# Stored comparison matrices for the attention passes and the last edge pass of a four-layer graph network

## Chip, cores and metric

One core of one Trainium2 chip. The metric is the device time of one execution in microseconds. The engines are TensorE (PE; its weight loads are PEld), VectorE (DVE), ScalarE (ACT), GpSimd (POOL) and SyncE (SP, here an issuer of DMAs).

## The reference

Node features x (12500 x 64) go through four blocks, each of the form x = x + layer(relu(layernorm(x))). The edges (212500, sorted by destination, self loops among them) are the same in all four: 

```python
# 0: scores per head from h and Wh, a softmax over all nodes, messages h[src] * attn[src]
out = elu(segment_sum(msg, dst).reshape(n, -1) @ weight)
# 1: edge MLP, summed by the source node
msg = relu(concat([x[row], x[col]]) @ W.T + b); agg = segment_sum(msg, row)
# 2: three attention convolutions (8, 8 and 1 heads)
e = leaky_relu(alpha_src[src] + alpha_dst[dst], 0.2); m = segment_max(e, dst)
ex = exp(e - m[dst]); s = segment_sum(ex, dst)
out = segment_sum((ex / s[dst]) * h[src], dst)
# 3: edge MLP with 32 edge attributes, mean by the receiver
h = relu(relu(concat([x[sender], edge_attr]) @ W1a + b1a) @ W1b + b1b); sums = segment_sum(h @ W1c + b1c, receiver)
```

## The kernel before

Nodes are padded to 98 tiles of 128 (7 chunks of 14), edges to 1664 tiles of 128: 104 groups (NG) of 16 tiles (GT), a group being 4 quads of 4 tiles (QT). The phases run one after another with a barrier between them; in each, every engine has a program of its own and they meet in semaphores. `Tally.at(it, n)` is the count that stands for the n-th event of turn `it`.

The opening is two phases. `b0a` takes the layernorm of a chunk (`LayerNormChunk`, L2431 to L2453: mean, centring and variance on VectorE, square and root on ScalarE) and then, pair of tiles by pair, transposes h (L2381), copies it (L2405, ScalarE), multiplies it by Wh (L2393) and forms the scores on VectorE (product L1772, sum L1774). ScalarE and VectorE do the norm of chunk j ahead of the pairs of chunk j - 1. Ahead of the last chunk's pairs VectorE tests whether the destinations are in order (L1779 to L1783). `b0b` does the softmax over nodes (L1818 to L1836) and builds the table of layer 0: TensorE (L1862), a product (L1844) and a sum over four heads (L1849), both on VectorE.

A pass over the edges visits all 1664 tiles. For each tile GpSimd issues one indirect DMA that fetches 128 rows of a node table (`gather`, L112, called at L1283). An "equal" matrix of 128 x 128 says which edges of a tile have the same key; TensorE multiplies it with the messages (L1319), which leaves the sum of its segment in every row. The results go to HBM (L1326 to L1334) and a later phase picks the row of each node. The first pass `e0` also stores each equal matrix as bf16 in `equal_d` (L519). The later passes over the destinations, `eg1` to `eg3` (attention) and `e3` (attributes), are made by `edge_pass` (L1162), which builds the matrices anew: SP loads values and row numbers (L1269, L1271; for `e3` the attributes at L1265), VectorE casts the keys (L1288), TensorE spreads each tile's keys over the columns (L1306, four transposes a quad), VectorE compares (L1296).

Attention goes by groups in three stages, new, mid and old, with four gather buffers and turns of four groups. For mid: 48 small matmuls spread the destination's term (L1376) with a bf16 copy of the equal matrix (L1470, ScalarE), VectorE adds and forms the score (L1418, L1420), a transpose (L1380), two scans that find the segment's maximum (L1426, L1428), a transpose back (L1384), difference (L1433), exponent on ScalarE (L1458), copy of the maximum (L1460) and of the weights (L1440), and the message (L1443), a product over 128 x 2048. For old: the sums.

The last pass goes by quads, one quad between steps: spread, transpose of the attributes (L1340), first product (L1348, L1349), second (L1356, L1358), sum. It has one buffer each for the first and second product, and at the end of each turn of four groups it is drained. GpSimd's gathers wait for the row numbers and for the sums that set their buffer free.

Two pieces of the schedule that the change touches:

```python
e.wait_ge(summed.sem, summed.at(it, (k + 1) * QUADS - U + t // QT))
gather(e, got[k][:, t, :], table[:, :], rows[k][:, t, 1:2]).then_inc(gathered[k].sem, 16)
```

At the start of a pass GpSimd and ScalarE issue small primes (L1275, L1531), tiny DMAs that set the semaphores of the buffers going. In the attention passes the load of row numbers into buffer k waits for that buffer's prime, in `e3` it does not.

## Time and profile before

| | us |
|---|---|
| median of 3 runs | 16291.71 (16290.06 to 16293.24) |
| profiled execution | 16290.92 |
| its span, first to last instruction | 16289.2 |
| mean granted clock of TensorE | 0.721 |
| PE busy | 10195.6 (63%) |
| DVE busy | 7687.6 (47%) |
| ACT busy | 5296.7 (33%) |
| POOL busy | 10917.5 (67%) |
| DMA | 1693.45 MB, 104 GB/s |

Busy shares are means over the whole span. The time of a DMA issue on GpSimd that the profile calls "issue" is not busy time.

### The profile page before, as it was taken

What the parts mean: (1) busy time and instruction counts of PE and PEld (TensorE: products, weight loads), DVE (VectorE), ACT (ScalarE), POOL (GpSimd) and SP (SyncE); (2) the same over time, 40 slices, a digit from 0 to 9 for tenths busy, and PEclk for the clock granted to TensorE, in tenths of its full rate; (3) what the DMA queues carried; (4) which work ended last, traced back from release to release, by engine and by line L of the source; (5) the groups of instructions that cost most, each with busy time, mean ns of one, the idle gap of its engine ahead of it and who ended that gap; (6) DMA issues with size and microseconds to landing.
All of it is one profiled execution on the core that took longest, in us unless ns stands there. A gap on an engine that the chain in (4) does not pass through costs nothing. (4 is left out here: it accounts for less than half of the span.)

```text
span 16289.2 us, 279764 instructions
## 1 busy us (share of the span) xinstructions
PE 10195.6 (63%) x78780; PEld 8993.9 (55%) x78780; DVE 7687.6 (47%) x27108; ACT 5296.7 (33%) x13270; POOL 10917.5 (67%) x11305
## 2 busy tenths in 40 slices
PE   6555541777776984555542555552566665888886
PEld 4455541555556974555542555551555554777775
DVE  6555553787774544444445444445333335222223
ACT  2555541677763321222221222220111112222221
POOL 2777767677773017777767777776777774777773
PEclk9777765898888985666665666665555555999996
DMA  4444441222223542444432444442222221333331
GB/s 141 149 149 147 148 124 50 97 96 93 93 93 116 183 140 67 119 120 119 118 106 64 121 119 120 120 120 50 55 58 58 59 57 47 115 119 120 121 121 49
DMA packets 823924, 1693.45 MB, mean 104 GB/s; under 512 B 372690, under 2 KB 451873, under 8 KB 782429
## 3 DMA queue, kind: packets, MB, share of 16 engines
q0 software_dynamic: 361472, 581.36, 15.3%
q1 hardware_dynamic: 354189, 525.12, 10.5%
q10 hardware_dynamic: 107776, 582.40, 9.2%
q14 instruction: 416, 3.41, 0.1%
q8 instruction: 71, 1.16, 0.0%
HBM read 853.53 MB, written 863.86 MB: 105 GB/s over the span
## 5 line engine op out<-in xcount | busy, mean ns | idle before, releaser
L112 POOL DMA_INDIRECT eg_got<-gat_table,eg_rows x4992 | 4730.4, 948 | 1542.5 <-issue 1513.3
L112 POOL DMA_INDIRECT e_got<-table,e_rows x3328 | 3154.8, 948 | 1028.3 <-issue 1006.8
L1319 PE MATMUL eg_ps_sum<-eg_got,eg_equal 128*128 128x136 f32 (+1 forms) x9984 | 2240.0, 396 | 894.6 <-DVE eg_got L1443 893.8
L1319 PEld LDWEIGHTS eg_ps_sum<-eg_got,eg_equal 128*128 128x128 f32 x9984 | 2051.9, 298 | 1004.5 <-issue 966.3
L1296 DVE TENSOR_TENSOR eg_equal<-eg_ps_key,eg_key 128x512 f32<-128x512 f32 x1248 | 863.0, 692 | 2426.2 <-PE eg_ps_key L1306 2414.1
L117 POOL DMA_INDIRECT sorted_rows<-sort_rows,sort_dest x1664 | 1617.1, 972 | 530.5 <-issue 478.2
L1326 ACT ACTIVATE eg_outs<-eg_ps_sum 128x544 f32<-128x544 f32 (+1 forms) x1248 | 655.6, 544 | 2614.4 <-PE eg_ps_sum L1319 2604.3
L1306 PE MATMUL eg_ps_key<-ident,eg_key 128*128 128x128 f32 x4992 | 1167.5, 380 | 190.0 <-DVE eg_key L1288 189.6
L1306 PEld LDWEIGHTS eg_ps_key<-ident,eg_key 128*128 128x128 f32 x4992 | 956.6, 212 | 193.4 <-DVE eg_key L1288 191.6
L567 PE MATMUL e_ps_sum<-e_got,e_equal 128*128 128x64 f32 x3328 | 632.2, 353 | 669.9 <-DMA e_got<-table,e_rows 669.9
L567 PEld LDWEIGHTS e_ps_sum<-e_got,e_equal 128*128 128x128 f32 x3328 | 590.2, 266 | 688.8 <-DMA e_got<-table,e_rows 374.0
L1380 PE MATMUL eg_small<-ident,eg_score 128*128 128x128 f32 (+1 forms) x312 | 136.8, 438 | 1217.3 <-DVE eg_score L1420 1217.3
L449 DVE TENSOR_SCALAR e_hot<-iota_free,e_part_f 128x128 bf16<-128x128 bf16 x4992 | 875.3, 279 | 0.0
L951 PE MATMUL sort_ps_look<-sort_table,sort_hot_t 128*128 128x128 f32 x3328 | 828.1, 333 | 11.1 <-ACT sort_hot_t L974 0.2
L1527 DVE TENSOR_SCALAR e_got<-e_ps_second 128x512 f32<-128x512 f32 x416 | 287.8, 692 | 1126.4 <-PE e_ps_second L1358 1124.3
L969 ACT ACTIVATE sort_dist<-sort_ps_hi,iota_part 128x128 f32<-128x128 f32 x1664 | 611.9, 368 | 484.5 <-PE sort_ps_bc L925 449.5
L1380 PEld LDWEIGHTS eg_small<-ident,eg_score 128*128 128x128 f32 (+1 forms) x312 | 46.7, 150 | 1244.3 <-DVE eg_score L1420 1244.3
L443 DVE TENSOR_TENSOR e_equal<-e_ps_key,e_key 128x512 f32<-128x512 f32 x416 | 286.5, 689 | 940.1 <-PE e_ps_key L557 939.2
L870 DVE TENSOR_SCALAR sort_hot<-iota_free,sort_num 128x128 bf16<-128x128 bf16 x3328 | 730.2, 276 | 0.0
L496 ACT ACTIVATE e_dist<-iota_free,e_part_f 128x128 bf16<-128x128 bf16 x1664 | 528.1, 389 | 559.5 <-DVE e_part_f L437 381.9
L974 ACT ACTIVATE sort_hot_t<-sort_dist,sort_one 128x128 f32<-128x128 f32 x1664 | 664.0, 399 | 4.6 <-issue 0.5
L1458 ACT ACTIVATE eg_got<-eg_diff 128x128 f32<-128x128 f32 (+1 forms) x312 | 88.3, 283 | 1770.6 <-DVE eg_diff L1433 1770.6
(520 smaller groups left out, 24466.8 us busy)
## 6 DMA issues: line engine op xcount, KB each, us to landing
gat_out<-eg_outs ACTq DMA_DIRECT2D x208, 1152.0 KB
out<-e_outs ACTq DMA_DIRECT2D x208, 512.0 KB
out<-e_outs ACTq DMA_DIRECT2D x104, 1024.0 KB
values_q<-e_zeros_b SPq DMA_DIRECT2D x104, 768.0 KB
sort_value<-values_q SPq DMA_DIRECT2D x104, 768.0 KB
eg_got<-gat_table,eg_rows POOLq DMA_INDIRECT x4992
gat_out<-eg_outs ACTq DMA_DIRECT2D x104, 528.0 KB
e_rows<-sorted_rows SPq DMA_DIRECT2D x104, 520.0 KB, 4.3
```

What stands on the lines that cost most here:

```text
L112: return e.indirect_dma_start(out, None, table, bass.IndirectOffsetOnAxis(ap=index, axis=0), **kw)
L117: return e.indirect_dma_start(table, bass.IndirectOffsetOnAxis(ap=index, axis=0), rows, None, **kw)
L449: last_i = e.tensor_scalar(hot[q % 2][:, a, end, i, :], self.iota_free[:, :], part_f[k % 2][:, a, end, t:t + 1], None, ALU.is_equal)
L567: last_i = e.matmul(ps_sum[q % 2][:, i, 0:D], equal[k % 2][:, t, :], got[k][:, t, :], start=True, stop=True)
L870: last = e.tensor_scalar(hot[s % 2][:, a, :], self.iota_free[:, :], num[k][:, a, t:t + 1], None, ALU.is_equal)
L951: e.matmul(ps_look[s % 2][:, 0:P], hot_t[s % 2][:, :], table[s % 2][:, :], start=True, stop=True).then_inc(looked.sem, 1)
L969: e.activation(dist[s % 2][:, :], ps_hi[s % 2][:, 0:P], ACT.Abs, scale=-1.0, bias=self.iota_part[:, :]).then_inc(bc_seen.sem, 1)
L974: e.activation(hot_t[s % 2][:, :], dist[s % 2][:, :], ACT.Relu, scale=-1.0, bias=one[:, :]).then_inc(hotted_t.sem, 1)
L1296: e.tensor_tensor(equal[k % NE][:, tiles, :], ps_key[q % 2][:, :, :], over(key[buf(k)][:, tiles], P), ALU.is_equal).then_inc(equaled.sem, 1)
L1306: last_i = e.transpose(ps_key[q % 2][:, i, :], key[buf(k)][:, t:t + 1].to_broadcast([P, P]), self.ident[:, :])
L1319: last_i = e.matmul(ps_sum[q % 2][:, i, 0:FG], equal[k % NE][:, t, :], got[k][:, t, :], start=True, stop=True)
L1326: e.activation(outs[k % 2][:, tiles, 0:FG], ps_sum[q % 2][:, :, 0:FG], ACT.Copy).then_inc(copied.sem, 1)
```

## The change

`edge_pass` becomes two functions, and neither spreads nor compares keys any more: both load the bf16 matrices of the first pass from `equal_d` by SP (512 KB a group), and ScalarE converts each quad to f32 (`act_equal`).

- `gat_pass`: turns of eight groups with eight row and gather buffers, four stages (new, a, b, old) instead of three, so that score and message of a group are a stage apart. The 48 small matmuls use the loaded bf16 matrix itself.
- `attr_pass`: two buffers each for the attribute transpose, the first and second product; the steps stand two quads apart and are no longer drained at a turn's end. Row numbers are loaded first, after the prime of their buffer, then attributes, then the matrix.
- `b0a`: norm split into parts (`centre`, `variance`, `scale` on VectorE; `square`, `square_root` on ScalarE) that stand between the pairs of the chunk before; four buffers for products, and the sum of a pair after the next pair's product.
- `b0b`: VectorE does the products alone; GpSimd adds the four heads in three additions a pair, with four product buffers.

```diff
-    def edge_pass(self, name, kind, table, out, last, values=None, heads=1, ch=D, weights=None):
+    def gat_pass(self, name, table, out, last, values, heads, ch):
...
+        rows = [ph.sb(f"rows{k}", [P, GT, 2], I32) for k in G8]
+        value = [ph.sb(f"value{k}", [P, GT, HEADS]) for k in G4]
+        got = [ph.sb(f"got{k}", [P, GT, FG]) for k in G8]
+        equal_b = [ph.sb(f"equal_b{k}", [P, GT, P], BF16) for k in G4]
+        equal = [ph.sb(f"equal{k}", [P, QT, P]) for k in G4]
...
+        def sync(e):
+            with e.Fori(0, turns_of_8) as it:
+                for k in G8:
+                    g = bass.ds(it * n8 + k, 1)
+                    e.wait_ge(cuts.sem, cuts.at(it, 5 * (k - 3)))
+                    e.dma_start(value[k % 4][:, :, :], values_v[g, :, :, :].rearrange("g p t c -> (g p) t c")).then_inc(loaded[k].sem, 16)
+                    e.wait_ge(gathered[k].sem, gathered[k].at(it, 0))
+                    e.dma_start(rows[k][:, :, :], source[g, :, :, :].rearrange("g p t c -> (g p) t c")).then_inc(loaded[k].sem, 16)
+                    e.wait_ge(equaled.sem, equaled.at(it, quad(k - 3, 0)))
+                    e.dma_start(equal_b[k % 4][:, :, :], equal_v[g, :, :, :].rearrange("g p t c -> (g p) t c")).then_inc(brought[k % 4].sem, 16)
+        def gpsimd(e):
+            for k in G8:
+                e.dma_start(ph.prime(), self.ident[0:16, 0:1]).then_inc(gathered[k].sem, 16)
...
+        def pe_stage(e, it, new, a, b, old):
+            if b is not None:
+                e.wait_ge(topped.sem, topped.at(it, b + 1))
+                e.transpose(small[b % 4][:, 3, :], top[:, :], self.ident[:, :]).then_inc(top_up.sem, 1)
+            if old is not None:
+                pe_sum(e, it, old, 0)
+            if a is not None:
+                e.wait_ge(cuts.sem, cuts.at(it, 5 * a + 5))
+                e.wait_ge(brought[a % 4].sem, brought[a % 4].at(it, 1 + a // 4))
+                e.wait_ge(key_down.sem, key_down.at(it, a + 1))
+                for t in range(GT):
+                    for c in range(3):
+                        last_i = e.matmul(small[a % 4][:, 1, t * heads:(t + 1) * heads], equal_b[a % 4][:, t, :],
+                                          cut[a % 2][:, c, t, :], start=c == 0, stop=c == 2)
+                last_i.then_inc(filled.sem, 1)
+            if old is not None:
+                pe_sum(e, it, old, 1)
+                pe_sum(e, it, old, 2)
+            if a is not None:
+                e.wait_ge(scores.sem, scores.at(it, 2 * a + 2))
+                e.transpose(small[a % 4][0:W, 2, :], score[a % 2][:, :, :].rearrange("p t h -> p (t h)"),
+                            self.ident[:, :]).then_inc(score_up.sem, 1)
+            if old is not None:
+                pe_sum(e, it, old, 3)
+            if new is not None:
+                e.wait_ge(repeated.sem, repeated.at(it, new + 1))
+                e.wait_ge(message.sem, message.at(it, new - 3))
+                e.transpose(small[new % 4][0:W, 0, :], key_rep[new % 2][:, :, :].rearrange("p t h -> p (t h)"),
+                            self.ident[:, :]).then_inc(key_up.sem, 1)
...
+            if b is not None:
+                e.wait_ge(top_up.sem, top_up.at(it, b + 1))
+                e.wait_ge(exped.sem, exped.at(it, b))
+                e.tensor_tensor(diff[:, :, :], score[b % 2][:, :, :], by_tile(small[b % 4][:, 3, 0:W]), ALU.subtract).then_inc(less.sem, 1)
+            if a is not None:
+                e.wait_ge(masked.sem, masked.at(it, 2 * a + 1))
+                e.tensor_scalar(mask[0:W, 1:P], mask[0:W, 1:P], -1.0, BIG, ALU.add, ALU.mult).then_inc(masked.sem, 1)
+                e.wait_ge(filled.sem, filled.at(it, a + 1))
+                e.wait_ge(gathered[a % n8].sem, gathered[a % n8].at(it, 1 + a // n8))
+                e.tensor_tensor(plus[:, :, :], by_tile(small[a % 4][:, 1, 0:W]), got[a % n8][:, :, HF:FG], ALU.add).then_inc(scores.sem, 1)
+                e.wait_ge(scores.sem, scores.at(it, 2 * a + 1))
+                e.scalar_tensor_tensor(score[a % 2][:, :, :], plus[:, :, :], 0.2, plus[:, :, :], ALU.mult, ALU.max).then_inc(scores.sem, 1)
+            if b is not None:
+                rows_b, weight = got[b % n8], by_tile(small[b % 4][:, 1, 0:W])
+                e.wait_ge(exped.sem, exped.at(it, b + 1))
+                e.wait_ge(m_kept.sem, m_kept.at(it, b + 1))
+                e.tensor_copy(weight, rows_b[:, :, HF:FG]).then_inc(weighed.sem, 1)
+                e.wait_ge(weighed.sem, weighed.at(it, b + 1))
+                hs = by_head(rows_b[:, :, 0:HF], heads)
+                e.tensor_tensor(hs, hs, over(weight, ch), ALU.mult).then_inc(message.sem, 1)
+            if a is not None:
+                e.wait_ge(score_up.sem, score_up.at(it, a + 1))
+                e.wait_ge(masked.sem, masked.at(it, 2 * a + 2))
+                e.wait_ge(top_up.sem, top_up.at(it, a))
+                e.tensor_tensor_scan(run[0:W, :], mask[0:W, 0:P], small[a % 4][0:W, 2, :], 0.0, ALU.add, ALU.max).then_inc(ran.sem, 1)
+                e.wait_ge(ran.sem, ran.at(it, a + 1))
+                e.tensor_tensor_scan(top[0:W, ::-1], mask[0:W, P:0:-1], run[0:W, ::-1], 0.0, ALU.add, ALU.max).then_inc(topped.sem, 1)
...
+        def act_equal(e, it, q):
+            k, i = divmod(q, QUADS)
+            e.wait_ge(brought[k % 4].sem, brought[k % 4].at(it, 1 + k // 4))
+            e.wait_ge(summed.sem, summed.at(it, q - 3))
+            e.activation(equal[q % 4][:, :, :], equal_b[k % 4][:, tiles_of(i), :], ACT.Copy).then_inc(equaled.sem, 1)
+        def act_stage(e, it, new, a, b, old):
+            if old is not None:
+                act_copy(e, it, old, 0)
+            if b is not None:
+                e.wait_ge(less.sem, less.at(it, b + 1))
+                e.activation(got[b % n8][:, :, HF:FG], diff[:, :, :], ACT.Exp).then_inc(exped.sem, 1)
+                e.wait_ge(stored[b % 2].sem, stored[b % 2].at(it, b // 2))
+                e.activation(outs[b % 2][:, :, FG:FO], by_tile(small[b % 4][:, 3, 0:W]), ACT.Copy).then_inc(m_kept.sem, 1)
+            for i in range(QUADS):
+                if (old if i < 2 else b) is not None:
+                    act_equal(e, it, quad(b - 1 if old is None else old, i + 2))
+                if old is not None and i + 1 < QUADS:
+                    act_copy(e, it, old, i + 1)
+            if old is not None:
+                act_store(e, it, old)
+            if new is not None:
+                e.wait_ge(key_up.sem, key_up.at(it, new + 1))
+                e.wait_ge(masked.sem, masked.at(it, 2 * (new - 1)))
+                e.activation(key_t[new % 2][0:W, :], small[new % 4][0:W, 0, :], ACT.Copy).then_inc(key_down.sem, 1)
...
+            stage(e, 0, 0, None, None, None)
+            stage(e, 0, 1, 0, None, None)
+            stage(e, 0, 2, 1, 0, None)
+            with e.Fori(0, turns_of_8 - 1) as it:
+                for k in G8:
+                    stage(e, it, k + 3, k + 2, k + 1, k)
...
+    def attr_pass(self, name, table, out, last, weights):
...
+            e.wait_ge(self.attr_copied, 16)
             with e.Fori(0, TURNS) as it:
                 for k in G4:
-                    g = bass.ds(it * len(G4) + k, 1)
-                    if attr:
-                        e.wait_ge(first.sem, first.at(it, (k + 1) * QUADS - U))
-                        e.dma_start(attrs[k][:, :, :], attrs_v[g, :, :, :].rearrange("g p t c -> (g p) t c")).then_inc(loaded[k].sem, 16)
-                        e.wait_ge(equaled.sem, equaled.at(it, (k + 1) * QUADS - U))
-                    else:
-                        e.wait_ge(cuts.sem, cuts.at(it, 5 * (k + 1 - n4)))
-                        e.dma_start(value[k][:, :, :], values_v[g, :, :, :].rearrange("g p t c -> (g p) t c")).then_inc(loaded[k].sem, 16)
-                        e.wait_ge(gathered[k].sem, gathered[k].at(it, 0))
+                    g = bass.ds(it * n4 + k, 1)
+                    e.wait_ge(gathered[k].sem, gathered[k].at(it, 0))
                     e.dma_start(rows[k][:, :, :], source[g, :, :, :].rearrange("g p t c -> (g p) t c")).then_inc(loaded[k].sem, 16)
+                    e.wait_ge(first.sem, first.at(it, (k + 1) * QUADS - U))
+                    e.dma_start(attrs[k][:, :, :], attrs_v[g, :, :, :].rearrange("g p t c -> (g p) t c")).then_inc(brought[k].sem, 16)
+                    e.wait_ge(equaled.sem, equaled.at(it, (k + 1) * QUADS - U))
+                    e.dma_start(equal_b[k][:, :, :], equal_v[g, :, :, :].rearrange("g p t c -> (g p) t c")).then_inc(brought[k].sem, 16)
...
+        def behind(e, *parts):
+            reach = 2 * (len(parts) - 1)
+            def step(it, q, end=None):
+                for i, part in enumerate(parts):
+                    mine = q + reach - 2 * i
+                    if mine >= 0 and (end is None or mine < end):
+                        part(e, it, mine)
+            for q in range(-reach, 0):
+                step(0, q)
             with e.Fori(0, TURNS - 1) as it:
-                for k in G4:
-                    stage(e, it, k + 2, k + 1, k)
-            for k in G4:
-                left = [g if g < n4 else None for g in (k + 2, k + 1, k)]
-                stage(e, TURNS - 1, *left)
+                for q in range(U):
+                    step(it, q)
+            for q in range(U):
+                step(TURNS - 1, q, U)
...
+            behind(e, pe_attr, pe_first, pe_second, pe_sum)
+            behind(e, act_attr, act_relu, act_equal, act_copy)
...
+        lin_a = ChunkLinear(self, ph, "lin_a", h, wh[:, :, :].rearrange("d h e -> d (h e)"), H0 * D, 1, norm.ready, bufs=(2, 4), keep=h_t)
...
+        def products(e, j, some):
+            for b, ts in list(lin_a.batches(j))[some]:
+                e.wait_ge(lin_a.made, b + 1)
+                if b >= 4:
+                    e.wait_ge(scored, b - 3)
+                hb = h[:, ts, :].unsqueeze(2).to_broadcast([P, 2, H0, D])
+                e.tensor_tensor(prod_a[b % 4][:, :, :, :], lin_a.ps_o[b % 4][:, :, :].rearrange("p t (h e) -> p t h e", h=H0),
+                                hb, ALU.mult).then_inc(lin_a.out, 1)
+                if b:
+                    scores(e, b - 1)
+        def scores(e, b):
+            e.wait_ge(lin_a.out, b + 1)
+            e.reduce_sum(score[:, 2 * b:2 * b + 2, :], prod_a[b % 4][:, :, :, :], axis=AX.X).then_inc(scored, 1)
...
+            norm.vector(e, 0)
+            for j in range(n_chunks):
+                if j + 1 < n_chunks:
+                    e.wait_ge(x_in[j + 1], 16)
+                    norm.centre(e, j + 1)
+                    products(e, j, slice(0, 2))
+                    norm.variance(e, j + 1)
+                    products(e, j, slice(2, 4))
+                    norm.scale(e, j + 1)
+                    products(e, j, slice(4, None))
                 else:
                     in_order(e)
-                if j:
-                    lin_a.vector(e, j - 1, scores)
+                    products(e, j, slice(0, None))
+            scores(e, PAIRS - 1)
...
+            norm.scalar(e, 0)
+            for j in range(n_chunks):
+                if j + 1 < n_chunks:
+                    norm.square(e, j + 1)
+                lin_a.scalar(e, j, slice(0, 4))
+                if j + 1 < n_chunks:
+                    norm.square_root(e, j + 1)
+                lin_a.scalar(e, j, slice(4, None))
...
+            for b in range(PAIRS + 2):
+                if b < PAIRS:
+                    e.wait_ge(read, b + 1)
+                    if b >= 2:
+                        e.wait_ge(second, b - 1)
+                    e.tensor_tensor(part[b % 2][:, 0], prod_b[b % 4][:, :, 0, :], prod_b[b % 4][:, :, 1, :], ALU.add).then_inc(first, 1)
+                if 1 <= b < PAIRS + 1:
+                    e.wait_ge(first, b)
+                    if b >= 3:
+                        e.wait_ge(summed, b - 2)
+                    e.tensor_tensor(part[(b - 1) % 2][:, 1], part[(b - 1) % 2][:, 0], prod_b[(b - 1) % 4][:, :, 2, :], ALU.add).then_inc(second, 1)
+                if b >= 2:
+                    e.wait_ge(second, b - 1)
+                    e.tensor_tensor(y[:, 2 * b - 4:2 * b - 2, :], part[b % 2][:, 1], prod_b[(b - 2) % 4][:, :, 3, :], ALU.add).then_inc(summed, 1)
...
-                    e.reduce_sum(y[:, ts, :], prod_b[(b - 1) % 2][:, :, :, :].rearrange("p t h e -> p t e h"),
-                                 axis=AX.X).then_inc(summed, 1)
+            for b in range(PAIRS):
+                ts = slice(2 * b, 2 * b + 2)
+                e.wait_ge(made, b + 1)
+                if b >= 4:
+                    e.wait_ge(summed, b - 3)
+                e.tensor_tensor(prod_b[b % 4][:, :, :, :], ps_o[b % 4][:, :, :].rearrange("p t (h e) -> p t h e", h=H0),
+                                over(att[:, ts, :], D), ALU.mult).then_inc(read, 1)
```

## Rows read from the trace of the kernel before

**Rows 1.** Windows: stretch, us, busy PE, PEld, DVE, ACT, POOL (instructions), clock, DMA, GB/s.
```profile
600.00:800.00 200.00, 106.28 (x800) 98.97 (x799) 109.59 (x555) 111.98 (x279) 151.52 (x160) 0.72 0.45 148
7000.00:7200.00 200.00, 119.06 (x989) 110.90 (x990) 87.35 (x198) 47.24 (x80) 151.27 (x160) 0.65 0.41 120
12000.00:12200.00 200.00, 124.03 (x988) 113.30 (x988) 69.17 (x200) 38.32 (x80) 151.52 (x160) 0.52 0.25 58
14600.00:14800.00 200.00, 175.55 (x1346) 156.12 (x1346) 55.32 (x89) 56.66 (x119) 151.28 (x160) 0.97 0.38 115
```

**Rows 2.** Groups of GpSimd by line: first, first attention and last pass (mean in ns).
```profile
L112 POOL DMA_INDIRECT e_got<-table,e_rows x1664 | 1581.3, 950 | 517.8 <-issue 505.9 <-DMA e_rows<-pairs_d 10.7 <-PE e_ps_sum L567 1.2
...
L112 POOL DMA_INDIRECT eg_got<-gat_table,eg_rows x1664 | 1577.0, 948 | 514.2 <-issue 506.1 <-DMA eg_rows<-pairs_d 7.3 <-PE eg_ps_sum L1319 0.9
...
L112 POOL DMA_INDIRECT e_got<-table,e_rows x1664 | 1573.5, 946 | 510.6 <-issue 500.9 <-PE e_ps_sum L1319 6.1 <-DMA e_rows<-pairs_d 3.5
```

**Rows 3.** Costliest groups of the page: comparisons of all three attention passes.
```profile
L1296 DVE TENSOR_TENSOR eg_equal<-eg_ps_key,eg_key 128x512 f32<-128x512 f32 x1248 | 863.0, 692 | 2426.2 <-PE eg_ps_key L1306 2414.1
```

**Rows 4.** Timeline, start of the first attention pass: start, us, engine, [idle before].
```profile
6343.41 0.35 SPq L1271 DMA_DIRECT2D eg_rows<-pairs_d  x1
...
6347.18 1.04 POOL L112 DMA_INDIRECT eg_got<-gat_table,eg_rows  x1 [7.26 <-DMA eg_rows<-pairs_d]
```

**Rows 5.** Timeline, all engines, end of the first attention pass.
```profile
8435.36 0.29 DVE L1418 TENSOR_TENSOR eg_diff<-eg_small,eg_got 128x128 f32<-128x128 f32 x1 [8.94 <-DMA eg_got<-gat_table,eg_rows]
...
8438.33 3.65 PE L1319 MATMUL eg_ps_sum<-eg_got,eg_equal 128*128 128x136 f32 x16
8438.36 0.62 ACT L1326 ACTIVATE eg_outs<-eg_ps_sum 128x544 f32<-128x544 f32 x1 [10.49 <-PE eg_ps_sum L1319]
...
8438.90 0.31 ACT L1458 ACTIVATE eg_got<-eg_diff 128x128 f32<-128x128 f32 x1
...
8439.80 2.29 DVE L1443 TENSOR_TENSOR eg_got<-eg_got,eg_small 128x2048 f32<-128x2048 f32 x1
```

**Rows 6.** Timeline of GpSimd, start of the last pass.
```profile
13849.15 2.05 POOL L1275 DMA_DIRECT2D e_prime<-ident  x4 [133.29 <-POOLq L105]
13854.74 1.04 POOL L112 DMA_INDIRECT e_got<-table,e_rows  x1 [3.54 <-DMA e_rows<-pairs_d]
```

**Rows 7.** Timeline of TensorE, end of the last pass.
```profile
15943.48 0.27 PE L1348 MATMUL e_ps_first<-ident,e_got 128*128 128x128 f32 x1
...
15944.91 0.38 PE L1356 MATMUL e_ps_second<-w_b_rows,w_one_rows 3*128 3x512 bf16 x1
...
15946.22 1.06 PE L1319 MATMUL e_ps_sum<-e_got,e_equal 128*128 128x128 f32 x8
15947.11 0.60 PE L1306 MATMUL e_ps_key<-ident,e_key 128*128 128x128 f32 x4
...
15947.66 0.27 PE L1348 MATMUL e_ps_first<-ident,e_got 128*128 128x128 f32 x1
```

**Rows 8.** Timelines of ScalarE and TensorE in the first opening phase.
```profile
64.44 0.95 ACT L2451 ACTIVATE feat<-feat 128x896 f32<-128x896 f32 x1 [7.23 <-DVE feat L2438]
...
66.87 0.63 ACT L2405 ACTIVATE b0t_h_t<-b0a_lin_a_ps_t 64x256 f32<-64x256 f32 x2
...
67.29 2.07 PE L2393 MATMUL b0a_lin_a_ps_o<-b0a_wh,b0t_h_t 64*128 64x256 f32 x4 [5.79 <-ACT b0t_h_t L2405]
...
162.84 2.04 PE L2393 MATMUL b0a_lin_a_ps_o<-b0a_wh,b0t_h_t 64*128 64x256 f32 x4 [2.53 <-DVE feat L1774]
```

**Rows 9.** Groups by line and shape, second opening phase.
```profile
L1862 PE MATMUL b0b_ps_o<-b0b_wo,b0t_h_t 64*128 64x256 f32 x196 | 84.0, 632 | 4.8 <-DMA b0b_wo<-in_L_gnn_weight 4.8
...
L1818 POOL TENSOR_SCALAR_AFFINE_SELECT b0b_att<-feat 128x392 f32<-128x392 f32 x1 | 1.2, 1248 | 14.9 <-POOLq L105 14.9
```

**Rows 10.** Timelines of TensorE and VectorE, end of the second opening phase.
```profile
257.73 5.32 PE L1862 MATMUL b0b_ps_o<-b0b_wo,b0t_h_t 64*128 64x256 f32 x12
...
266.64 1.99 DVE L1849 TENSOR_REDUCE feat<-b0b_prod 128x128 f32<-128x512 f32 x2
```

568 lines of the change are left out of this document (233 added, 335 removed).

## Prediction

> **What bounds the kernel now.** I read the windows first, then the groups of the page by engine and pass, then the timelines at the two ends of a pass, and last the opening stage. The windows [rows 1] set 200 us of four passes over the edges side by side: the first pass, the first and third attention pass, the last pass. Look at how little they have in common: VectorE is busy for 109.59, 87.35, 69.17 and 55.32 us, TensorE for 106 to 176, the DMA moves 148, 120, 58 and 115 GB/s, the granted clock is 0.72, 0.65, 0.52 and 0.97. And yet each window holds exactly 160 gathers. GpSimd's groups [rows 2] say why: 1664 gathers a pass, 950, 948 and 946 ns each, and nearly all the time between them is "issue", GpSimd waiting for nothing that the profile shows. Busy time, issue and the small waits divided by 1664 (leaving out the first wait for row numbers) give 1255.0 ns in the first pass (1581.3 + 505.9 + 1.2 us), 1252.3 in the first attention pass (1577.0 + 506.1 + 0.9 = 2084.0 us) and 1250.4 in the last (1573.5 + 500.9 + 6.1 = 2080.5 us). A group of 16 tiles takes 20.0 us for that reason alone. The other engines follow.
>
> **The change part by part.** The sum is made against the profiled execution, 16290.9 us (span 16289.2), which is 0.8 below the median of 16291.7.
>
> *Steady state of the three attention passes and the last pass.* Removed: the key spreads on TensorE, VectorE's comparisons (863.0 us in the attention passes [rows 3], 0.69 us a quad, 2.8 us a group) and a conversion. Added: a 512 KB load and four conversions on ScalarE a group. Per 20.0 us VectorE goes from 8.7 us (87.35 / 10 [rows 1]) to 5.9. ScalarE has 4.7, loses one conversion of a whole group and gains four of a quad; the conversion of bf16 to f32 isn't in the trace, and at 0.62 us, the copy of a quad of sums [rows 5], even with nothing subtracted ScalarE stands at 7.2. TensorE has 11.9 us at clock 0.65 and loses 16 transposes. In the last pass TensorE takes 4.18 us a quad, 0.55 of it for the spread's four transposes and one of the attributes [rows 7]; without the four 3.74 stay, 15.0 a group. None reaches 20.0, so all this work lay beside the gathers and its removal buys **0**; nor does it help that the last pass is no longer drained each turn, since its gathers wait 6.1 us in all for sums [rows 2]. Each wait put on SP's queue (values, row numbers, equal matrices, in that order) stands ahead of the next group's row numbers; the matrix of a group waits until that of four groups before is converted, which leaves the row numbers more than one group, 20 us, ahead of their gathers. If that cover went, GpSimd would wait. The load adds 0.52 MB / 20.0 us = 26 GB/s: 146, 84 and 141 GB/s, no more than the 148 that the first pass carries. Bounds for the gather rate: the first pass's 1255.0 ns (+2.7 ns x 1664 = +4.5 us per attention pass, 4.6 x 1664 = +7.7 in the last) and the last pass's 1250.4 (-1.9 x 1664 = -3.2 per attention pass, 0 in the last). I take 0, since the first and third attention pass fit the same 160 gathers at 120 and 58 GB/s.
>
> By the Trainium skill, DMA: Bandwidth & Descriptors, section SWDGE vs HWDGE vs iDMA, GpSimd writes the descriptors of its gathers into rings in SBUF, and VectorE can lock it out during its 2-port modes, so that less work on VectorE would mean faster gathers. The trace agrees at most within the 946 to 950 ns of [rows 2]; by the rule the sum would go to the lower bound.
>
> *The ends of an attention pass.* GpSimd opens with four small primes and the first row load waits for the first of them. The first gather, at 6347.18, follows the primes' end after 7.26 us [rows 4]; they take 2.05 [rows 6], so they began at 6337.9, and the load went out 5.5 us later, at 6343.41 [rows 4]. Eight primes instead of four cost 2.06 us more if the wait lasts to the last of them, nothing if to its own: 0 to +2, I take +0.8. At the end, the last rows have landed at T = 8435.36 (the scores), and the last message ends at 8439.80 + 2.29 = T + 6.7 [rows 5]. With four stages the message of the group before stands on VectorE between scores and scans, and the exponent of the last group behind a copy of sums on ScalarE: scores 0.7, weight copy 0.3, older message 2.3, scans 0.9 make T + 4.2; then a transpose (0.4), a quad's sums (3.65 / 2 = 1.8) and the copy (0.62) make T + 7.0; from the exponent's start to the message's end it took 3.2 us (8438.90 to 8442.09 [rows 5]): T + 10.2 to 10.4 with small gaps. So +3.7; bounds +2 (the copy isn't late) to +7 (two sums ahead). Start and drain: +4.5 a pass, **+13.5** for three, +6 to +27.
>
> *The ends of the last pass.* Row numbers were loaded at once: first gather 13854.74, 5.6 us after the primes began [rows 6]. Now they wait for the prime, as in [rows 4]: 5.5 until the load goes out and 3.8 until the gather, 9.3 us: +3.7. In the drain TensorE is dense: a quad's first step takes 1.43, its second 1.31, its sums 0.89 [rows 7]. In the old pipeline the steps stand one quad apart: when the last group has landed, 4 first steps, 5 second, 6 sums and 2 spreads with attributes (0.55) are open, 18.7 us; two quads apart it is 4, 6 and 8 without spreads, 20.7: +2.0 (0 to +2.5). Together **+5.7**, 0 to +8 where the prime lands earlier.
>
> *The opening, first half.* ScalarE's copy that TensorE waits for goes out at 66.87, behind the square of the next chunk's norm (64.44 + 0.95 = 65.39) and its root; TensorE stalls 5.79 us at 67.29 [rows 8]. The change puts four copies ahead of the root, but not ahead of the square, and the square still waits for the centring that VectorE does after the products of the chunk before. So the copy can go at 65.4 instead of 66.87: 1.45 us at six places (the first chunk and five boundaries), and the 2.53 us stall at the order test [rows 8] goes with four PSUM buffers: **-11.2**. Bounds: -7 (two of the places covered by something else) and -33 (5.79 whole at five boundaries, 2.53 and 1.45).
>
> *The opening, second half.* VectorE's product and sum over heads end at 266.64 + 1.99 = 268.63 [rows 10]; TensorE is itself busy with 84.0 us in 196 matmuls, 1.71 us a pair [rows 9], and ends at 257.73 + 5.32 = 263.05. With the sum on GpSimd TensorE becomes late next: 263.05, one product 0.69, three additions. An addition on GpSimd isn't in the trace. Its nearest row is the selection over 392 columns, 1.25 us [rows 9], 0.41 us for 128: end at 265.0, **-3.5**. Upper bound: two inputs at twice that, 2.45 us a pair and 49 pairs from about 184, ends near 304, +36; GpSimd takes over from 0.57 us an addition (1.71 / 3). Lower bound: additions at nothing, -5.
>
> The Trainium skill, GPSIMD Engine Reference, section 4.1, gives an elementwise operation on a tile to VectorE and calls GpSimd about twice as slow for two inputs. Against VectorE's 0.29 us for 128 columns [rows 5] that is an estimate of 0.57 us an addition, by which this half ends even. No run here shows it.
>
> Sum: 0 + 13.5 + 5.7 - 11.2 - 3.5 = +4.5; 16290.9 + 4.5 + 0.8 = **16296 us**.
>
> **The rivals.** *Naive overlap:* all the first half's stalls go, -33 instead of -11.2: 16274. For it: TensorE is the densest engine there; against it: the centring behind the products. *GpSimd's rate moves with DMA load:* +4.5 x 3 + 7.7 = +21: 16317. For it: 1255.0 ns in the busiest pass; against: equal rates at 58 and 120 GB/s. *Gathers at their floor:* -3.2 x 3: 16286; this is also where the rule of the first citation leads. *It takes out what it says:* if VectorE's 863.0 us or TensorE's spreads were on the path, the time would fall by hundreds of us, to some 15400; the 160 gathers per window speak against it. *Slower:* in the last pass TensorE would need 15.0 us of 20.0, with gaps, instead of being nearly dense, and rows with gaps show clocks of 0.72 and 0.65 [rows 1] where the dense pass has 0.97. The attention passes have such clocks with room to spare; the last pass hasn't. It decides below 0.97 x 15.0 / 20.0 = 0.73: at 0.70, 20.8 us a group, +0.8 x 104 = +83: 16379. Against it: a TensorE that is late is dense again. *Additions too slow:* up to +39 on the forecast, 16335.
>
> **How the numbers follow.** Forecast 0.52, naive overlap 0.10, rate with load 0.11, floor 0.10, on the path 0.03, clock 0.07, additions 0.04, a stage or wait that I didn't see, slower, 0.03. The range from 16270 to 16322 takes in the first four cases with the bounds of the ends; 0.17 is left out. About 0.2% (33 us) is what a measurement of this kernel can tell from no change. The first four cases lie within it (0.83), and a part of the additions (0.02); faster 0.04 (the path and a corner of the overlap), slower 0.11 (clock, the rest of the additions, the unseen).
>
> **What would show it.** Right: 160 gathers in 200 us in every pass with VectorE down by some 28 us of 200 in the attention passes; the same means of 946 to 950 ns; the first gather of the last pass later by 3.7 us; the last message of an attention pass some 10 us after its scores; stalls of about 4.3 us at the chunk boundaries; the second half's last sum near 265. Wrong: waits of GpSimd for row numbers or sums within a pass, a clock under 0.73 in the last one, or gathers off 945 to 951 ns.

## The result and the profile after

The changed kernel takes 16318.2 us in the median against 16293.4 for the kernel before, 24.8 us more. The ratio is 1.0015 with a 95% interval of [1.0009, 1.0020]: slower, within the 0.2% that the text ahead called no change. Some executions, of the kernel before too (and those of `e5_start`, `h1_half_before` and `h3_load` below), lie about 820 us higher, in the records all of it in one phase without gathers (922 us, or 1747 with TensorE granted 0.50, its lower level), and their totals are left out of all medians, ratios and differences. The forecast was 16296, range 16270 to 16322. The profiled execution took 16302.0 us, the least of the changed kernel, with a span of 16300.3, which is 11.1 more than the span before. The account below explains these 11.1 us; the other 14 of the 24.8 can't be read from a trace.

The steady state first: windows of the first pass, the first and third attention pass and the last pass in the profile after (stretch, us, busy PE, PEld, DVE, ACT, POOL with instructions, clock, DMA, GB/s), against [rows 1].

```profile
600.00:800.00 200.00, 110.36 (x799) 103.02 (x798) 111.57 (x560) 112.70 (x280) 151.23 (x161) 0.71 0.45 149
7000.00:7200.00 200.00, 104.47 (x830) 92.39 (x830) 57.89 (x160) 52.07 (x110) 151.34 (x160) 0.50 0.47 145
12000.00:12200.00 200.00, 93.04 (x847) 86.45 (x845) 39.92 (x163) 42.84 (x112) 151.23 (x161) 0.50 0.33 85
14600.00:14800.00 200.00, 162.29 (x1197) 144.86 (x1198) 27.66 (x40) 75.90 (x160) 151.23 (x161) 0.91 0.46 146
```

VectorE lost 29 us of 200 in the attention passes and half its work in the last one, TensorE 13 to 31 us, the DMA rose to 145, 85 and 146 GB/s (worked out: 146, 84 and 141). And the windows hold 160 or 161 gathers, as before. TensorE's granted clock fell, from 0.65 to 0.50 (the lower level, 1.2 GHz, throughout) in the first attention pass and from 0.97 to 0.91 in the last, and that cost nothing within these passes: no gather waited more than 0.3 us for sums. The groups of GpSimd in the first, first attention and last pass, against [rows 2]:

```profile
L113 POOL DMA_INDIRECT e_got<-table,e_rows x1664 | 1577.9, 948 | 517.8 <-issue 503.9 <-DMA e_rows<-pairs_d 10.9 <-PE e_ps_sum L568 3.0
...
L113 POOL DMA_INDIRECT eg_got<-gat_table,eg_rows x1664 | 1580.9, 950 | 516.1 <-issue 506.8 <-DMA eg_rows<-pairs_d 9.3
...
L113 POOL DMA_INDIRECT e_got<-table,e_rows x1664 | 1570.2, 944 | 514.5 <-issue 499.5 <-DMA e_rows<-pairs_d 7.6 <-PE e_ps_sum L1523 7.3
```

Means of 948, 950 and 944 ns instead of 950, 948 and 946: two of them within what unchanged passes differ from profile to profile, the middle one a little slower, which comes back below. So the time went at the ends. Starts and ends of GpSimd's bursts in the two timelines give the account (us; a start runs from the last small gather of the phase before to the first gather of the pass, an end from the pass's last gather to the first transfer of the phase after):

| stretch | before | after | difference | forecast |
|---|---|---|---|---|
| opening, to the first gather | 291.9 | 277.1 | -14.8 | -14.7 |
| end of the first pass | 44.8 | 37.0 | -7.8 | none |
| starts of the attention passes | 13.7, 13.9, 13.4 | 17.6, 16.6, 17.6 | +10.7 | +2.4 |
| the passes | 2084.0, 2083.6, 2083.8 | 2087.7, 2087.2, 2078.4 | +2.0 | 0 |
| their ends | 70.4, 69.4, 61.6 | 76.6, 77.6, 67.2 | +19.9 | +11.1 |
| start of the last pass | 138.9 | 143.0 | +4.1 | +3.7 |
| last pass | 2080.5 | 2077.0 | -3.5 | 0 |
| its end | 50.0 | 53.8 | +3.8 | +2.0 |
| all else | | | -3.3 | 0 |

The sum is the 11.1 us between the spans. Of "all else" the first pass has -3.6 and the scatters of the sort -4.0, in code that the change doesn't touch.

Start of the first attention pass after, timeline (start, us, engine, [idle before]), against [rows 4]:

```profile
6307.49 3.95 POOL L1245 DMA_DIRECT2D eg_prime<-ident  x8 [4.34 <-POOLq L106]
...
6314.75 0.35 SPq L1239 DMA_DIRECT2D eg_rows<-pairs_d  x1
...
6320.74 1.02 POOL L113 DMA_INDIRECT eg_got<-gat_table,eg_rows  x1 [9.30 <-DMA eg_rows<-pairs_d]
```

Eight primes take 3.95 us, the row load goes out 7.26 us after they began (5.5 before) and the gather follows it after 5.99 (3.77 before); loads of 512 KB now stand among the loads of the first groups. That they slow the row load is borne out in part by `h3_load` below, where the old passes carry such loads too: its gathers follow after 5.7, 5.4 and 3.6 us. In the other two passes the row load goes out 2.5 and 1.8 us later than before, and the gather follows 0.1 and 2.5 us later.

End of the same pass, all engines, against [rows 5]:

```profile
8411.92 0.29 DVE L1327 TENSOR_TENSOR eg_plus<-eg_small,eg_got 128x128 f32<-128x128 f32 x1 [16.14 <-DMA eg_got<-gat_table,eg_rows]
...
8412.78 2.29 DVE L1337 TENSOR_TENSOR eg_got<-eg_got,eg_small 128x2048 f32<-128x2048 f32 x1
...
8418.23 0.62 ACT L1350 ACTIVATE eg_outs<-eg_ps_sum 128x544 f32<-128x544 f32 x1 [2.17 <-PE eg_ps_sum L1261]
8418.75 0.30 ACT L1371 ACTIVATE eg_got<-eg_diff 128x128 f32<-128x128 f32 x1
8420.44 0.28 ACT L1373 ACTIVATE eg_outs<-eg_small 128x128 f32<-128x128 f32 x1 [1.39 <-DMA gat_last<-eg_outs]
...
8421.15 2.29 DVE L1337 TENSOR_TENSOR eg_got<-eg_got,eg_small 128x2048 f32<-128x2048 f32 x1
...
8426.51 1.17 PE L1261 MATMUL eg_ps_sum<-eg_got,eg_equal 128*128 128x136 f32 x8 [0.35 <-ACT eg_equal L1364]
...
8430.55 0.62 ACT L1350 ACTIVATE eg_outs<-eg_ps_sum 128x544 f32<-128x544 f32 x1 [0.41 <-PE eg_ps_sum L1261]
```

With T = 8411.92, the older message stands where it was forecast (8412.78), the exponent behind a copy of sums (8418.23) too. But the copy of the maximum, which the weights wait for, then waits 1.39 us for a store of the group that used its buffer, and the last message ends at T + 11.5 instead of T + 10.3. The last copy of sums starts at T + 18.6, 7.1 us after that message, with 72 matmuls of sums, nine quads, behind T. Before, it was 56 matmuls, seven quads, and the last copy of sums started at T + 11.4, 4.6 us after its message:

```profile
8446.72 0.62 ACT L1326 ACTIVATE eg_outs<-eg_ps_sum 128x544 f32<-128x544 f32 x1 [0.30 <-PE eg_ps_sum L1319]
```

Start of the last pass, against [rows 6]. The wait for the prime is there, but shorter than forecast (3.1 us instead of 5.5 from the primes to the load), and the row load takes 6.6 us to its gather, longer than forecast (3.8):

```profile
13853.07 2.05 POOL L1480 DMA_DIRECT2D e_prime<-ident  x4 [133.32 <-POOLq L106]
13856.14 0.36 SPq L1472 DMA_DIRECT2D e_rows<-pairs_d  x1
...
13862.75 1.03 POOL L113 DMA_INDIRECT e_got<-table,e_rows  x1 [7.63 <-DMA e_rows<-pairs_d]
```

The opening, against [rows 8]: the copy that TensorE waits for goes out right behind the square, the root isn't ahead of it any more, and the stall is 3.96 us instead of 5.79.

```profile
60.56 0.95 ACT L2539 ACTIVATE feat<-feat 128x896 f32<-128x896 f32 x1 [6.98 <-DVE feat L2515]
61.42 0.63 ACT L2477 ACTIVATE b0t_h_t<-b0a_lin_a_ps_t 64x256 f32<-64x256 f32 x2
...
61.83 1.22 PE L2465 MATMUL b0a_lin_a_ps_o<-b0a_wh,b0t_h_t 64*128 64x256 f32 x2 [3.96 <-ACT b0t_h_t L2477]
```

The halves of the opening meet at GpSimd's first operation of the second phase, before and after:

```profile
176.83 1.25 POOL L1818 TENSOR_SCALAR_AFFINE_SELECT b0b_att<-feat 128x392 f32<-128x392 f32 x1 [14.94 <-POOLq L105]
...
163.63 1.25 POOL L1882 TENSOR_SCALAR_AFFINE_SELECT b0b_att<-feat 128x392 f32<-128x392 f32 x1 [12.96 <-POOLq L106]
```

So the first half is 13.2 us shorter. Second half of the opening, against [rows 9] (groups by line) and [rows 10] (timeline):

```profile
L1934 PE MATMUL b0b_ps_o<-b0b_wo,b0t_h_t 64*128 64x256 f32 x196 | 84.0, 632 | 5.1 <-DMA b0b_wo<-in_L_gnn_weight 5.1
...
L1893 POOL TENSOR_TENSOR b0b_part<-b0b_prod 128x128 f32<-128x128 f32 x49 | 22.1, 452 | 22.3 <-DVE b0b_prod L1921 15.2 <-issue 6.8
...
252.51 0.86 POOL L1901 TENSOR_TENSOR feat<-b0b_part,b0b_prod 128x128 f32<-128x128 f32 x2
```

TensorE's 84.0 us are the bound now, and additions of 0.45 us, 0.41 apart (250.69, 251.10 and 251.51 in the same timeline), fit beside them. The last addition ends at 253.37 (268.63 before), 15.3 us sooner, of which the second half has 2.1.

### The profile page after: what moved, and what is told of

The parts are those of the page before. It is cut to its first block and busy times, and to the rows that moved or that the text cites. A ratio compares the mean times of both kernels' runs of the same rounds, so it can differ in the third digit from the quotient of the medians.

```text
span 16300.3 us, 265797 instructions
## 1 busy us (share of the span) xinstructions
PE 9467.5 (58%) x72124; PEld 8242.1 (51%) x72124; DVE 6399.3 (39%) x25288; ACT 5610.4 (34%) x14622; POOL 10979.0 (67%) x11464
## 5 line engine op out<-in xcount | busy, mean ns | idle before, releaser
L1261 PE MATMUL eg_ps_sum<-eg_got,eg_equal 128*128 128x136 f32 (+1 forms) x9984 | 2550.0, 438 | 183.9 <-ACT eg_equal L1364 170.0
L1261 PEld LDWEIGHTS eg_ps_sum<-eg_got,eg_equal 128*128 128x128 f32 x9984 | 2276.8, 329 | 279.7 <-issue 119.0
L1327 DVE TENSOR_TENSOR eg_plus<-eg_small,eg_got 128x128 f32<-128x128 f32 (+1 forms) x312 | 79.1, 253 | 4420.7 <-DMA eg_got<-gat_table,eg_rows 4420.7
L1364 ACT ACTIVATE eg_equal<-eg_equal_b 128x512 f32<-128x512 bf16 x1248 | 777.2, 623 | 2.5 <-issue 2.5
L1502 PE MATMUL e_ps_first<-ident,e_got 128*128 128x128 f32 x1664 | 491.3, 295 | 410.8 <-DMA e_got<-table,e_rows 410.8
L952 PEld LDWEIGHTS sort_ps_look<-sort_table,sort_hot_t 128*128 128x128 f32 x3328 | 543.0, 205 | 202.5 <-issue 31.1
```

The costliest lines, as they stand in the source:

```text
L952: e.matmul(ps_look[s % 2][:, 0:P], hot_t[s % 2][:, :], table[s % 2][:, :], start=True, stop=True).then_inc(looked.sem, 1)
L1261: last_i = e.matmul(ps_sum[q % 2][:, t % QT, 0:FG], equal[q % 4][:, t % QT, :], got[k % n8][:, t, :], start=True, stop=True)
L1364: e.activation(equal[q % 4][:, :, :], equal_b[k % 4][:, tiles_of(i), :], ACT.Copy).then_inc(equaled.sem, 1)
```

## The experiments

**The three parts alone, and the change whole, on one chip.** `d1_open` is the kernel before with the new `b0a` and `b0b`; `d2_gat` with `gat_pass`, `d3_attr` with `attr_pass`:

```diff
-        self.edge_pass(f"eg{n}", "gat", table, out, last, values=self.values2, heads=heads, ch=ch)
+        self.gat_pass(f"eg{n}", table, out, last, self.values2, heads, ch)
...
-        self.edge_pass("e3", "attr", table, out, last, ch=H, weights=(w_attr, w_mid, b_rows, one_rows))
+        self.attr_pass("e3", table, out, last, (w_attr, w_mid, b_rows, one_rows))
```

> The kernel before with the new opening alone. My theory (read from the trace of the changed kernel, where the first gather of the first pass comes at 277.1 us instead of 291.9): 14.8 us faster than before, about 16279, all of it ahead of the first gather, and every pass over the edges unchanged. The rival, that the opening gains more and that the rest hides it: 20 us or more.

> The kernel before with the new attention passes alone. Theory, the ends: first gathers later by 3 to 4 us a pass, the time from the last gather to the next phase's first scatter longer by 6 to 8 us a pass, gathers within a pass as before (1249 to 1255 ns): +30 us in three passes, about 16324. Rival, the load on the DMA rate: spacing within a pass above 1255 ns, 4.5 us or more a pass in all three, and ends of +4.5 as predicted: +27 us, so the trace and not the time tells them apart. If neither held and the steady state gained, the time would be at or under 16294.

> The kernel before with the new last pass alone. Theory, the ends: first gather +4 us, drain +4 us, gathers of the pass unchanged near 1250 ns: +8 us, about 16302. Rival, the granted clock: it falls under 0.73 in the pass, gathers wait for sums, +50 us or more. Rival, the load: 1255 ns, +16 us in all.

> The changed kernel again, on the chip of the three parts and with a second profile. Theory: the parts add up, -14.8 + 30.6 + 8 = +24 us on the kernel before, about 16318; phases that the change doesn't touch are equal to those before within some us from profile to profile. Rival: the parts don't add up (they share something, such as the rate of the gathers), and the rest is more than 8 us.

The kernel before takes 16271.7 us on this chip.

| kernel | us | against before | first gather | end of first pass | attention starts | attention ends | last pass, start and end |
|---|---|---|---|---|---|---|---|
| d1_open | 16241.0, 16243.3 | -29.6 | 275.9 | 35.6 | 13.1, 13.2, 13.1 | 69.5, 69.3, 61.5 | 139.6, 49.6 |
| d2_gat | 16305.6 | +33.9, ratio 1.0021 [1.0011, 1.0031] | 290.8 | 44.1 | 16.3, 16.6, 16.4 | 74.9, 74.4, 67.7 | 141.5, 49.3 |
| d3_attr | 16271.3, 16272.3 | 0.0 | 290.8 | 45.1 | 12.8, 13.3, 12.5 | 69.1, 68.6, 61.6 | 140.4, 53.0 |
| d4_after | 16286.7 | +15.0, ratio 1.0010 [0.9999, 1.0021] | 276.3 | 36.6 | 16.6, 16.1, 16.4 | 75.0, 76.1, 67.3 | 142.5, 50.9 |

Each part moves its own stretches: starts +3.2 to +3.9 and ends +5.1 to +6.2 a pass in `d2_gat` against `d1_open` and `d3_attr`, some 27 of the +30 that were expected, and the opening's 15 and 8.5 to 9.5 us. The last pass alone gains and loses nothing that the time shows, where +8 was expected; in its profile the end is 3.3 to 3.6 us longer than in `d1_open` and `d2_gat`, the start (140.4) lies between theirs. The parts add to +4.3 and the whole is at +15.0: the rest is over the 8 us that were set, so by the number the rival holds. The account by stretches says where some of it is. The last phase, which no part touches, runs on TensorE and took from its last gather on 147.3 us in `d1_open`, 155.4 in `d2_gat`, 153.8 in `d3_attr` and 155.4 in `d4_after`, at different granted clocks. Windows of 268 us from its first gather on, `d1_open` and `d4_after`:

```profile
15961.90:16230.00 268.10, 178.99 (x868) 155.71 (x868) 92.49 (x203) 44.59 (x82) 100.56 (x98) 0.61 0.12 36
...
15997.10:16265.00 267.90, 181.20 (x836) 157.46 (x836) 90.34 (x197) 43.26 (x80) 101.51 (x98) 0.58 0.11 34
```

In equal lengths of time `d1_open` got through 868 matmuls at 0.61 and `d4_after` through 836 at 0.58. So some 6 to 8 of the 29.6 us are probably no merit of the opening, which has 23 to 24 in its own stretches. This stays a guess, as the kernel before has no profile on this chip (on another it took 150.5 us there). Why the clock differs is open.

**What the first addition costs, and where.** The 8 us at the end of the first pass were foreseen by nobody. The lines are GpSimd's first operation in the phase behind the first pass, in the kernel before; the first addition of the new opening; and the first operation in that phase again, in the changed kernel and with the opening alone:

```profile
2424.75 0.15 POOL L2717 IOTA f_pr_begin_i<- 128x13 int32 x1 [44.48 <-issue]
...
175.62 0.86 POOL L1893 TENSOR_TENSOR b0b_part<-b0b_prod 128x128 f32<-128x128 f32 x2 [6.82 <-issue]
...
2398.22 0.16 POOL L2807 IOTA f_pr_begin_i<- 128x13 int32 x1 [36.33 <-POOLq L106]
...
2397.62 0.16 POOL L2763 IOTA f_pr_begin_i<- 128x13 int32 x1 [34.96 <-POOLq L105]
```

The phase began for the other engines at 2416.3 in the kernel before; GpSimd stood for 8.4 us more, ascribed to "issue", ahead of an index operation. With the additions in `b0b` this stop is gone there, and GpSimd stands for 6.82 us ahead of the first addition, some 5.3 of it after the first product had ended, while products fill their four buffers. The Trainium skill, GPSIMD Engine Reference, section 2.1 (Instruction dispatch), says that the first call to freshly loaded code on GpSimd pays a load of about 6 us without a visible instruction. The trace agrees in kind for the addition. The index operation fits it less well, since GpSimd had run one at 1.2 us already; that the additions leave in place what it needs is my reading. What the runs show is that the stop goes with the opening: the ends of the first pass are 44.0 to 45.1 us in all kernels with the old opening and 35.6 to 37.2 with the new one.

**Do the gathers hide the removed work?** Both kernels with half their gathers:

```diff
+                e.memset(got[k][:, :, :], 0.0).then_inc(clear, 1)
...
-                        gather(e, got[k][:, t, :], table[:, :], rows[k][:, t, 1:2]).then_inc(gathered[k].sem, 16)
+                        if t % 2 == 0:
+                            gather(e, got[k][:, t, :], table[:, :], rows[k][:, t, 1:2]).then_inc(gathered[k].sem, 16)
```

> The kernel before with the gathers of every second tile left out in the attention passes and the last pass (8 a group instead of 16; the buffers start at zero, so the results are not the reference's). Theory, the gathers' issue bounds the passes: they shrink until the next limit is met. In the last pass that is TensorE at 4.18 us a quad, 16.7 a group: some 1740 us instead of 2080. In the attention passes half the gathers are 10.0 us a group and TensorE had 11.9 at a clock of 0.65: between 1040 and 1300 us instead of 2083. Rival, another engine or the chain of stages bounds: the passes stay within 100 us of what they were.

> The changed kernel with the same gathers left out (8 a group, results not the reference's). Theory: the removed work shows only now. Last pass: TensorE needs 3.74 us a quad, 15.0 a group, some 1560 us against the 1740 of the kernel before with half its gathers. Attention passes: 1040 to 1250 us, at or under those of the kernel before with half its gathers. Rival, the change moved work that was no limit at either rate: no difference in the last pass beyond 30 us.

Groups of GpSimd in the first attention pass and in the last one, kernel before with half its gathers:

```profile
L112 POOL DMA_INDIRECT eg_got<-gat_table,eg_rows x832 | 790.9, 951 | 770.0 <-PE eg_ps_sum L1325 600.2 <-issue 164.1 <-DMA eg_rows<-pairs_d 5.7
...
L112 POOL DMA_INDIRECT e_got<-table,e_rows x832 | 784.5, 943 | 1043.7 <-PE e_ps_sum L1325 878.1 <-issue 165.6
```

And the changed kernel with half its gathers:

```profile
L113 POOL DMA_INDIRECT eg_got<-gat_table,eg_rows x832 | 789.8, 949 | 354.0 <-issue 239.8 <-DMA eg_rows<-pairs_d 67.0 <-PE eg_ps_sum L1267 47.2
...
L113 POOL DMA_INDIRECT e_got<-table,e_rows x832 | 784.6, 943 | 752.1 <-PE e_ps_sum L1535 558.1 <-issue 188.8 <-DMA e_rows<-pairs_d 5.2
```

From first to last gather the three attention passes and the last one take 1555, 1531, 1709 and 1828 us before and 1140, 1154, 1040 and 1531 after. So the change takes 415, 377, 669 and 297 us out, 1758 in all, once the gathers leave room for it, and next to nothing with all of them. The waits show it: 600.2 and 878.1 us for sums of TensorE before, 47.2 and 558.1 after. The third attention pass runs at 1249.7 ns a gather with no wait over 0.4 us: it is bound by its gathers even then. In the last pass TensorE is dense in both kernels (1552.65 of 1600 us before, 1400.00 of 1400 after), so there it is the work taken from TensorE that shows, with 1828 and 1531 us where 1740 and 1560 were expected. The attention passes of the kernel before missed my 1040 to 1300 us by far: TensorE was busy for 878.36 of 1400 us in the first, so the chain of stages held them too, and what the removed work and what the added stage and buffers gain there, these two runs don't part.

**The load on the gathers' rate.** `h3_load` adds the 512 KB loads to the old attention passes, `h4_small` takes them out of the new ones:

```diff
+                        e.dma_start(spare[k % 2][:, :, :], spare_v[g, :, :, :].rearrange("g p t c -> (g p) t c")).then_inc(spared[k % 2].sem, 16)
...
-                    e.dma_start(equal_b[k % 4][:, :, :], equal_v[g, :, :, :].rearrange("g p t c -> (g p) t c")).then_inc(brought[k % 4].sem, 16)
+                    e.dma_start(equal_b[k % 4][0:16, 0:1, :], equal_v[g, 0:16, 0:1, :].rearrange("g p t c -> (g p) t c")).then_inc(brought[k % 4].sem, 16)
```

> The kernel before, whose attention passes also load the stored matrix of every group (512 KB) into a spare buffer that nobody reads. In the profiles so far the gathers of the first two attention passes take 1252 to 1255 ns apart in the changed kernel and 1250 to 1252 in the old passes on the same chips, those of the third 1249 and 1250. Theory, the load slows them: 1253 to 1255 ns in the first two passes, +3 to +7 us each, no more than +1 in the third. Rival, the new order of the other engines does it: spacing as in the old passes, within 0.5 ns.

> The changed kernel with row loads that wait for no prime, whose attention passes load the stored matrices in full for the first eight groups only and after that one row of 16 partitions a group (so the sums of the later groups are not the reference's). It separates the load from the new order of the engines as the cause of the 2 to 7 us that the first two passes gained: in the changed kernels so far the gathers of the first and second pass are 3.7 to 6.3 ns further apart than those of the third, in the old passes 0 to 2.5, with the load added too. Theory, the new order of the engines: still 3.7 ns or more. Rival, the load in its new surroundings: 2.5 ns or less.

Groups of GpSimd in the first attention pass of each:

```profile
L112 POOL DMA_INDIRECT eg_got<-gat_table,eg_rows x1664 | 1574.1, 946 | 515.6 <-issue 505.5 <-DMA eg_rows<-pairs_d 8.8 <-PE eg_ps_sum L1334 1.2
...
L113 POOL DMA_INDIRECT eg_got<-gat_table,eg_rows x1664 | 1577.0, 948 | 516.5 <-issue 506.8 <-DMA eg_value<-values 9.7
```

With the load added the old passes run at 1250.5, 1249.9 and 1250.1 ns and 146 GB/s (in the first): no slower than the first two old passes without it, which have 1250.3 to 1252.4 in four profiles, and the theory of the load falls. Without it the new passes run at 1252.3, 1251.6 and 1248.7, the first two 3.6 and 2.9 ns above the third: between the two bounds that were set, so this run decides nothing. That the first two new attention passes lose up to 8 us each to the old ones of the same chip is measured (2081.3 and 2080.6 in `e8_best`, 2089.2 and 2088.0 in `e5_start`, one chip; 0.3 to 3.3 us on the chip of the three parts); why, stays open.

**Starts without primes.** The first turn's row loads wait for nothing, values follow them:

```diff
-                    e.wait_ge(gathered[k].sem, gathered[k].at(it, 0))
+                if j >= n8:
+                    e.wait_ge(gathered[k].sem, gathered[k].at(it, 1))
...
-                e.dma_start(ph.prime(), self.ident[0:16, 0:1]).then_inc(gathered[k].sem, 16)
```

> The changed kernel with row loads that wait for no prime, and row numbers ahead of values. Theory: the 16 to 17.6 us from the last small gather of the phase before to the first gather of an attention pass are the barrier (some 4), the wait for eight primes (7.3) and a row load slowed by the matrix loads behind it (6); without the primes 9 to 10 stay, -7 a pass, and about -5 in the last pass: -26 us on the changed kernel. Rival: the loads of the first matrices hold up the first gather, which then comes as late as it does now (0 to -3 a pass).

Timeline of its first attention pass:

```profile
7137.27 0.36 SPq L1238 DMA_DIRECT2D eg_rows<-pairs_d  x1
...
7143.34 0.98 POOL L113 DMA_INDIRECT eg_got<-gat_table,eg_rows  x1 [10.11 <-DMA eg_value<-values]
```

Starts of 10.1, 9.6 and 8.9 us where `e7_square`, on the same chip, has 18.5, 18.6 and 17.8: -8.7 a pass; the last pass starts at 136.1 instead of 143.1, -7.0. The gather still follows its row load after 6.1 us, so it is the wait ahead of the load that is gone. That is 33 us, where 26 were expected. The time of a kernel doesn't confirm the sum: with +15 to +25 for the changed kernel, 33 less would be 8 to 18 us under the kernel before, and `h4_small`, which has the same starts but smaller loads, is 26.8 under (16249.4 against 16276.2, one run each).

**Ends.** ScalarE in another order, and a buffer of its own for the maximum:

```diff
-            if old is not None:
-                act_copy(e, it, old, 0)
...
-                e.wait_ge(stored[b % 2].sem, stored[b % 2].at(it, b // 2))
-                e.activation(outs[b % 2][:, :, FG:FO], by_tile(small[b % 4][:, 3, 0:W]), ACT.Copy).then_inc(m_kept.sem, 1)
+                e.activation(m_own[b % 2][:, :, :], by_tile(small[b % 4][:, 3, 0:W]), ACT.Copy).then_inc(m_kept.sem, 1)
+            if old is not None:
+                act_equal(e, it, quad(old, 2))
+                act_equal(e, it, quad(old, 3))
```

> The changed kernel with another order of ScalarE in the attention passes: exponent and copy of the maximum ahead of the copies of sums, the maximum kept in a buffer of its own so that it doesn't wait for the store of two groups before, and the conversions of the last two quads ahead of the group's copies. Theory: in the drain the last message ends 3 us sooner (8.4 instead of 11.5 us after the scores) and the sums after it take 5.5 instead of 7.1 us, so that 74 to 77 us from last gather to the next scatter become 70 to 72: about -5 a pass, -14 in all. Rival: TensorE's sums of the last group set the end and nothing moves.

The last message ends at T + 8.3, as expected, 3.2 us sooner, and the pass's end doesn't move: 75.6, 75.4 and 67.5 us, against 75.4, 75.0 and 67.9 in `e5_start` on the same chip. Its last sums on TensorE, and what ScalarE does ahead of them:

```profile
8419.64 8.13 PE L1263 MATMUL eg_ps_sum<-eg_got,eg_equal 128*128 128x136 f32 x48
8429.78 2.68 PE L1263 MATMUL eg_ps_sum<-eg_got,eg_equal 128*128 128x136 f32 x16 [2.01 <-ACT eg_outs L1352]
...
8426.83 0.36 ACTq L1360 DMA_DIRECT2D gat_out<-eg_outs  x1
...
8427.98 1.15 ACT L1368 ACTIVATE eg_equal<-eg_equal_b 128x512 f32<-128x512 bf16 x2 [1.18 <-PE eg_ps_sum L1263]
8429.03 1.12 ACT L1352 ACTIVATE eg_outs<-eg_ps_sum 128x544 f32<-128x544 f32 x2
```

So in this order neither the exponent's place nor the store sets the end, and the rival holds. Nine quads of sums are open when the scores come, seven in the kernel before, each behind a conversion and a copy on ScalarE; in this order TensorE stood 2.01 us until a copy of sums that came behind two conversions and the older group's store. That a stage more in the pipeline is what costs the 6 us is the explanation that is left. It is argued from the count of quads, not shown: no run has the stage without the conversions, or more converted matrices.

**The square behind the copies.**

```diff
-                if j + 1 < n_chunks:
-                    norm.square(e, j + 1)
-                lin_a.scalar(e, j, slice(0, 4))
+                lin_a.scalar(e, j, slice(0, 2))
+                if j + 1 < n_chunks:
+                    norm.square(e, j + 1)
+                lin_a.scalar(e, j, slice(2, 4))
```

> The changed kernel with the square of the next chunk's norm behind the first two copies of a chunk instead of ahead of them. Theory: the stall of TensorE at a chunk boundary (3.96 us in the profile of the changed kernel) goes at five boundaries and in part at the first chunk: first gather of the first pass at 255 instead of 277 us, -21. Rival: VectorE's centring and products are late next, and less than 8 us go.

The first gather comes at 256.2 us, 22 sooner than in `e6_drain` on the same chip (278.0), and the time is 16290.8 against 16304.7 there, one execution each: 14 us, as 7 of the 22 are lost again in the attention passes and the last one, 1 to 3 each, which this edit doesn't touch. TensorE at the place where the stall was, now without a wait:

```profile
56.55 2.07 PE L2466 MATMUL b0a_lin_a_ps_o<-b0a_wh,b0t_h_t 64*128 64x256 f32 x4
58.55 0.63 PE L2454 MATMUL b0a_lin_a_ps_t<-ident,feat 128*64 128x128 f32 x2
59.12 2.07 PE L2466 MATMUL b0a_lin_a_ps_o<-b0a_wh,b0t_h_t 64*128 64x256 f32 x4
```

**A faster version.** Old passes, new opening, the square behind the copies, no primes:

> The old passes with the new opening, the square behind the first copies, and row loads that wait for no prime. Theory: -23 (opening) -21 (square) -5 in each attention pass and 0 to -2 in the last: about -60 us on the kernel before, a ratio of 0.9963. Rival: the parts hide each other, and it is no faster than the opening alone (-25 to -30).

Ratio 0.9963 [0.9950, 0.9976], 16224.4 us against 16282.5 on its chip, -58: first gather at 254.7, attention starts of 9.0, 9.2 and 9.3, ends of 70.0, 69.0 and 62.2. That is the -60 that was expected, and it beats the kernel before by 0.4%. The changed kernel itself was not run on this chip; elsewhere it was 15 and 25 us above the kernel before.

## Why the prediction came out as it did

**Steady state: right in what bounds it, too narrow in its bounds.** There are 160 gathers in 200 us, whatever was removed, and the reason given, GpSimd's issue, holds under the test of half the gathers. The last pass's clock of 0.91 stayed above the 0.73 from which the rival of the clock counted. But the bounds on the rate (-3.2 to +4.5 us an attention pass, 0 to +7.7 in the last) were broken in the first profile, by -5.3 in the third attention pass and -3.5 in the last, and the means of 944 ns there lie off the 945 to 951 that were to be a sign of being wrong. The first pass, which the change doesn't touch, moved by -3.6 too, and the old last pass of `d1_open` has 944 ns: the band was narrower than what differs from profile to profile. On one chip the first two attention passes lost 7 to 8 us to the old ones, outside the bounds as well. The rule by which VectorE locks GpSimd out of its descriptor rings during 2-port modes, so that less work on VectorE would speed the gathers (the Trainium skill, DMA: Bandwidth & Descriptors, section SWDGE vs HWDGE vs iDMA), was priced at -3.2 a pass: with VectorE down from 87 to 58 us in 200 the mean went from 948 to 950 ns, and the third attention pass gained 0.8 to 1.7 us on the chip of the three parts. So nothing of the rule shows here; whether the operations that went were in such a mode, no run tells.

**Opening: right in its sum by luck, short by a term.** The sum of -14.8 against -14.7 hides two errors that cancel. The first half gave -13.2 instead of -11.2: each of the six places gave 1.8 to 2.0 us, not 1.45 (5.79 to 3.96 at five, 4.90 to 2.87 at the first chunk). The second half gave -2.1 instead of -3.5, with 0.5 lost behind it. The order of the engines in both was as forecast, and an addition is 0.41 us apart from the next, as taken, below the 0.57 at which GpSimd would have become late and at which the prediction's other estimate stood. The 8 us that GpSimd gained in the phase behind the first pass weren't in the sum at all: I had not asked what else GpSimd's first addition brings forward.

**Starts of the attention passes: mis-sized.** The step "Eight primes instead of four cost 2.06 us more if the wait lasts to the last of them, nothing if to its own: 0 to +2, I take +0.8" measured +3.9, +2.7 and +4.2, all over its bound of +2. The primes' part was 1.7, 2.5 and 1.8, so the wait does last to about the last of them; the other 2.2, 0.1 and 2.5 are the row load itself, which I had left at 3.77 us though loads of 512 KB had been put among the first ones.

**Ends of the attention passes: mis-sized.** The step "So +3.7; bounds +2 (the copy isn't late) to +7 (two sums ahead)" measured +6.1, +8.2 and +5.6. The chain to the last message was right in its order, short by the wait for a store; that the sums after the message take as long as before was assumed and wrong (7.1 us against 4.6). Two more quads of sums are open then, and conversions stand among the copies; which of the two it is, `e6_drain` leaves open. Starts and ends together are +30.6 us, above their bound of +27.

**Last pass: right in size for its start, by luck, and short for its end.** The start measured +4.1 against +3.7, but the wait for the prime was 2.4 us shorter and the row load 2.8 us longer than forecast. The end measured +3.8 against +2.0, over its bound of +2.5. The eight quads of sums that I counted are there (64 matmuls behind the last gather, 48 before), but TensorE wasn't dense at the full clock: from 15939.8 to 15952.0 it was busy for 6.65 of 12.2 us with 0.58 granted, where the kernel before had 1.00 throughout its drain. Alone on another chip the new last pass cost nothing measurable in time.

**Total.** Of +4.5 forecast against +11.1 in the profile, +17 came from the mis-sized starts and ends of the attention passes (8.3 and 8.8), -8 from the unforeseen stop, the rest from small shares. That the range held is in part luck: the unforeseen -8 took back half of the +17, and 14 of the 24.8 us between the medians are in no account.

## What to carry to other kernels

Where one queue issues at a fixed rate and waits for nothing, count what it issues; work taken off any other engine is worth nothing there, and both kernels with half the issues show in two runs what it would be worth. A stage that is added to a pipeline, and big loads put among the first ones, are to be priced at the ends and starts of every pass: in the profile here the four passes cost 39 us there, more than the 23 that the opening gained. Small waits at starts that guard nothing in the first turn are worth looking for: without them the passes of the changed kernel began 7 to 9 us sooner. And a sum that comes out right should still be compared term by term: twice here it did so by errors that cancelled.

## What the runs showed of the hardware that was not expected

GpSimd's stop of 8.4 us ahead of an index operation behind the first pass, which is gone when a stop of 6.8 us stands ahead of additions put in earlier. TensorE's granted clock at 0.50 in the windows of all three attention passes, where it was 0.65, 0.70 and 0.52, with less work and the same time. An addition over 128 columns on GpSimd at 0.45 us, 0.41 apart, against VectorE's 0.29. And 0.2 to 4.8 ns more on each gather in the first two new attention passes than in the old ones of the same chip, which the load added to the old passes doesn't account for.
